# Toeplitz rows of the first two heads: from SBUF by one DMA a head, not from DRAM

**Profiler page.** How to read it: one execution, slowest core, us unless ns; L and a number is a source line. 1 busy time by engine, 2 the same in 40 slices (tenths; PEclk the granted TensorE clock), 3 DMA queues, 4 the chain that set the end, 5 groups by cost and what they waited for, 6 DMA issues and landing times.

```text
span 142.3 us, 2279 instructions
## 1 busy us (share of the span) xinstructions
PE 121.6 (85%) x628; PEld 77.8 (55%) x628; DVE 107.5 (76%) x229; ACT 68.0 (48%) x114; POOL 75.0 (53%) x80
## 2 busy tenths in 40 slices
PE   5979987969999998769797949999899979999740
PEld 5975553535554657653244415765666645776530
DVE  0585899998999999966975498997999854544610
ACT  4165349456995801334016964696387223234100
POOL 7399995876999997500067300044363445202250
PEclk9999999999999999965999999999999999999996
DMA  2789999999999900000612210001201220211010
GB/s 75 204 241 269 297 376 419 412 411 408 406 410 410 373 30 5 0 0 40 259 37 54 61 37 5 0 35 37 79 4 37 73 74 12 42 37 41 33 43 10
DMA packets 9632, 20.61 MB, mean 145 GB/s; under 512 B 1677, under 2 KB 5808, under 8 KB 9488
## 3 DMA queue, kind: packets, MB, share of 16 engines
q1 hardware_dynamic: 7488, 17.32, 33.2%
q0 software_dynamic: 1056, 2.51, 6.5%
q10 hardware_dynamic: 1072, 0.58, 1.8%
HBM read 18.26 MB, written 2.53 MB: 146 GB/s over the span
## 4 chain that ended last, share of the span: by engine, by line
DVE 39%; issue 19%; PE 13%; POOL 10%; DMA 9%; ACT 4%; DVEq 1%; ACTq 1%; POOLq 0%
DVE att L678 8%; POOL out_dram L394 7%; DVE store_w L816 6%; DVE ring L662 5%; DVE ring L668 4%; POOL xcs L385 3%; DMA store_w<-kpad_dram 3%; PE banks L963 3%; DMA xcs<-rows_dram,fetch 3%; DVE stats L603 3%; PE banks L965 2%; PE banks L964 2%; ACT store_w L495 2%; DVE ring L665 2%; DMA skip<-in_L_xattn_D_dram 2%
## 5 line engine op out<-in xcount | busy, mean ns | idle before, releaser
L1086 PE MATMUL banks<-store_w,ring 128*128 x264 | 47.0, 326 | 3.2 <-DVE ring L827 1.1
L357 POOL TENSOR_TENSOR ring<-kT 128x440 f32<-128x440 f32 x32 | 33.7, 1094 | 5.0 <-PE banks L965 2.6
L1086 PEld LDWEIGHTS banks<-store_w,ring 128*128 128x128 f16 x264 | 25.3, 98 | 18.8 <-issue 4.9
L495 ACT ACTIVATE store_w<-store_w 128x1024 f16<-128x1024 f32 x24 | 24.9, 1051 | 18.6 <-POOL store_w L364 10.1
L394 POOL DMA_INDIRECT out_dram<-ring,store x11 | 11.2, 1014 | 37.6 <-DVE ring L843 37.6
L385 POOL DMA_INDIRECT xcs<-rows_dram,fetch x11 | 12.9, 1172 | 17.4 <-DVE miss L791 12.7
L816 DVE SCALAR_TENSOR_TENSOR store_w<-store_w 128x1024 f16<-128x1024 f32 x17 | 20.5, 1213 | 1.2 <-ACT store_w L495 1.2
L678 DVE TENSOR_REDUCE att<-ring 128x128 f32<-128x1024 f32 x16 | 19.3, 1207 | 0.0
L364 POOL TENSOR_TENSOR store_w<-store_w 128x1024 f16<-128x1024 f32 x7 | 14.9, 2143 | 2.7 <-ACT store_w L495 2.7
L963 PE MATMUL banks<-ring,store_w 128*128 128x416 f32 x32 | 14.4, 530 | 2.2 <-DVE ring L668 1.6
L964 PE MATMUL banks<-ring,store_w 128*128 128x416 f32 x32 | 13.8, 512 | 0.0
(11 more groups left out here) (116 smaller groups left out, 156.7 us busy)
## 6 DMA issues: line engine op xcount, KB each, us to landing
store_w<-in_L_ffn_gate_w_dram SPq DMA_DIRECT2D x8, 512.0 KB, 13.4
store_w<-in_L_ffn_up_w_dram SPq DMA_DIRECT2D x8, 512.0 KB, 14.0
store_w<-in_L_ffn_down_w_dram SPq DMA_DIRECT2D x8, 512.0 KB, 14.8
store_w<-kpad_dram SPq DMA_DIRECT2D x3, 512.0 KB, 6.8
rows_dram<-xcs SPq DMA_DIRECT2D x1, 1036.0 KB, 3.9
xcs<-in_ctx_dram SPq DMA_DIRECT2D x8, 128.0 KB, 3.2
xcs<-in_x_dram SPq DMA_DIRECT2D x8, 128.0 KB, 3.2
store_w<-kpad_dram ACTq DMA_DIRECT2D x2, 256.0 KB, 5.1
```

The lines of the kernel that those rows point to most:

```text
L357: nc.gpsimd.tensor_tensor(kv[:, u, a].rearrange("p (r n) -> p r n", r=APART), strided(k, 0, [(0, APART), (1, FIRSTS * B)]), strided(k, 0, ...
L495: nc.scalar.activation(part(q, 0), whole(q), ACT.Copy, scale=1.0 if q in POOL_SPLITS else WSCALE).then_inc(high_made, 1)
L1086: mm = nc.tensor.matmul(out, x_parts[:, x_low, k * P:k * P + P], w.rearrange("p o n -> p (o n)"), start=first, stop=(k == chunks - 1 and x ...
```

**Timings so far.**

| | before |
|---|---|
| median of 3 runs | 144.05 us |
| all runs | 143.86, 144.05, 148.27 us |
| profiled execution | 144.12 us, span 142.3 us |
| TensorE busy | 121.6 us (85% of the span) |
| VectorE busy | 107.5 us (76%) |
| GpSimd busy | 75.0 us (53%) |
| ScalarE busy | 68.0 us (48%) |

**Task.**

```python
kv = einsum("bhil,bhjl->bijhl", k, v)              # k = v = ctx, 16 heads of 8 channels
y = irfft(rfft(kv, 2L) * rfft(ssm_kernel, 2L))[..., :L]      # causal convolution, one kernel a head
out = einsum("bijhl,bhil->bjhl", y + kv * D, layernorm(x))
x = x + tanh(g_xattn) * out
h = layernorm(x)
route = sigmoid(h @ router_w); e = argmax(route)
x = x + tanh(g_ffn) * max(route) * ((silu(h @ gate_w[e]) * (h @ up_w[e])) @ down_w[e])
```

**Change tried.** Heads 0 and 1 get a DMA each that reads the 128 shifted rows straight from the head's partition of `kpad` in SBUF, issued on ScalarE's queue right behind the store of `kpad` to DRAM and ahead of the load of the router's weights. The one DMA that read both heads from DRAM after the store had landed goes away. The other heads are read from DRAM as before. The convolutions of heads 0 and 1 wait until both DMAs have landed.

```diff
+        def shifted_rows(h):
+
+            row = kpad[h:h + 1, :]
+            return bass.AP(row.tensor, row.offset, [[row.ap[0][0], 1], [1, P], [1, L]])
+
...
             act.dma_start(kpad_dram, kpad[:, :]).then_inc(kpad_out, 16)
+            for h in range(TR // 2):
+                act.dma_start(toep[:, h, :], shifted_rows(h)).then_inc(toep_first, 16)
             act.dma_start(wr[:, :, :], router_w.rearrange("(p k) e -> p k e", k=KD)).then_inc(wr_in, 16)
             act.wait_ge(k_turned, 1)
             keep_heads(copy, K_BANK[0][0], kT, 0, TR // 2, kT_first)
             act.wait_ge(kpad_out, 16)
-            act.dma_start(toep[:, 0:TR // 2, :], toeplitz(0, TR // 2)).then_inc(toep_first, 16)
             act.dma_start(toep[:, TR // 2:TR, :], toeplitz(TR // 2, TR // 2)).then_inc(toep_in[0], 16)
...
             def convolve(h):
                 t, u, par = h // TR, h % TR, h % 2
-                pe.wait_ge(toep_first if h < TR // 2 else toep_in[t], 16)
+                if h < TR // 2:
+                    pe.wait_ge(toep_first, TR // 2 * 16)
+                else:
+                    pe.wait_ge(toep_in[t], 16)
```

**Predicted.** The prediction took the slow SBUF read of the first two heads' rows to delay the first convolution, and most of that to reach the end: 144.05 + 5.1 - 1 = 148.1 us, range 143.3 to 150.2.

**After the run.** Run time went up by 6.3%.

| | before | after |
|---|---|---|
| median | 143.98 us | 152.88 us |
| profiled span | 142.3 us | 150.8 us |
| ratio, 95% interval | | 1.0627, 1.0588 to 1.0665 |

The change made the kernel 8.9 us slower. The forecast was 148.1 us, with a range up to 150.2. All ratios and their intervals, also those further down, leave out executions in a slower state of the chip (among them the 148.27 us of the kernel before and one of the four of the last experiment, 152.25 us), while the medians take them in.

A forecast was written before the change was run, and what follows sets the result against it.

The forecast's parts named there:

- The slow source and its landing near 16 us: Head of run: one SBUF corner gives about 26 GB/s, so 262 KB take 10.0 us and land near 16 us.
- The first convolution starts 5 us late: TensorE's first convolution, at 10.93 us before, waits for both heads' rows; counted as 5.1 us in the sum.
- GpSimd's products begin up to 0.9 us later: Two issues of about 0.5 us each precede ScalarE's first key copy; products still feed the first convolution by about 9 us.
- 1 us is taken back later: After the late start, later waits shrink; 1 us is taken off the delay that reaches the end.
- The gain that the change was after: The 2.26 us DRAM round trip leaves the path, but the first convolution can start at most 0.6 us earlier.

The follow-up runs named there:

- the last experiment: Changed kernel with 15 for 4 and 10 for 6 idle TensorE products, router's weights loaded ahead of the two SBUF reads: 150.41 us, ratio 1.0435.

**Why the kernel became slower, and why the forecast fell short.**

**Main cause.** All 262 KB of the first two heads' rows come out of two neighbouring partitions of SBUF, one a DMA, and came at only 22 to 28 KB a microsecond: the last row landed at 16.1 us, while the first convolution had started at 10.93 before. With the same bytes in the same rows read from sixteen partitions into a spare tile, and the two heads read from DRAM as ever, they came at about 90 KB a microsecond from 7 to 8 us, against 28 in the changed kernel, and the kernel took 146.86 us; from four neighbouring partitions they came at 23 and it took 154.99 us (one execution each). So the same read is slow or fast by the partitions that it comes from. Whether neighbouring partitions share one limit is not shown, since with four of them only about four of the sixteen DMA engines carried the reads. The Trainium skill, "SBUF — State Buffer", section "Door 1: The DMA port swizzle", puts partitions 0 to 3 on one port and 0 to 15 on four. Both runs agree, with 23 and about 90 KB a microsecond, though the first would also fit the fewer engines.

**The slow source and its landing near 16 us: right, its size by a guess.** The forecast said that one corner of SBUF hands out a sixteenth of the core's best DMA rate, 26 GB/s, so that the rows land near 16 us; measured 16.1. Nothing measured before showed what such a read gives, and it was not one engine's share: about 14 of the sixteen engines worked on the reads at a time and together moved 28 KB a microsecond (7 to 8 us). The Trainium skill, "Advanced Engine Details and Errata", section "DMA Bandwidth Details", gives 27.2 GB/s a port, which lies within the 22 to 28 KB a microsecond.

**"The first convolution starts 5 us late": too small by 1.9 us.** It started 6.94 us late, at 17.87. The forecast said that the router's weights queue behind the rows, and gave that no time. They landed at 16.95, and the column sums that need them stand ahead of the first convolution in TensorE's order and took 1.02 us in place of 0.51. With the router's weights loaded ahead of the rows, and more idle products on TensorE, the convolution started at 16.18 us, right behind the rows, 5.25 us late: the forecast's term without what queued behind it.

**"GpSimd's products begin up to 0.9 us later": 3.3 us, without harm.** They began at 9.20 in place of 5.90: the forecast counted about 0.5 us for the issue of each read, but the issue of the router's weights behind them, which it left as it was (0.45 us), took 2.72, and only then did ScalarE copy the first keys. The two products that the first convolution needs were there by 11.3 us, long before its start.

**What failed most: the forecast had only a later start, and the first two heads' products also took longer.** From the start of the first convolution to VectorE's product of head 1 the kernel before took 4.50 us, the changed one 7.12: 2.62 us more. The reason lies in the granted clock. TensorE stood idle for 4.27 us until the second context rows landed, its granted clock went from 1.00 to 0.50 (1.2 GHz), and a pair of products took 1.39 us in place of 0.70 until about 22.4 us. The idle time came from the same reads: while they ran, the DMA engines counted as busy 83% of the time and moved 40 GB/s in place of 238, so the other queue's context rows came late too, and ScalarE stood still in issues of 2.72 and 4.79 us. A forecast that says "lands late" has to say as well what the waiting engine does to its clock.

**"1 us is taken back later": right in size, by luck.** 6.94 + 2.62 = 9.56 us at VectorE's product of head 1, of which 8.5 us are left in the spans of the same two executions (150.8 - 142.3), and 8.9 between the medians (152.88 - 143.98). The forecast named no wait that would shrink, so its 1 us was a guess. It had 5.1 - 1 = 4.1 us in all.

**How far the two missing terms are shown.** With both eased (the router's weights loaded ahead of the rows, and more idle products on TensorE) the kernel was 6.2 us slower than before (150.41 against 144.23) in place of 8.9. At VectorE's product of head 1 the excess was 5.25 us of start and 1.52 us of products, 6.77 in all. The idle products alone gave 152.25 us, which the intervals don't tell from the changed kernel, since TensorE idled again (2.56 and 0.83 us) before the convolutions and its clock fell once more. With the DMAs untouched, the stretch from the first convolution to VectorE's product of head 1 still fell from 7.12 to 6.16 us there. So the clock's 2.62 us are in the main read from the rows; no run had the late rows at full clock throughout.

**The gain that the change was after was small in any case.** The 2.26 us store to DRAM was on the chain, but TensorE waited only 0.61 us for the rows before, since the column sums ended at 10.32.

**To carry to other kernels.**

Before a DMA's source is moved from DRAM to SBUF, count the partitions that it reads, not only the bytes: many overlapping rows out of one partition came at 28 KB a microsecond here, out of sixteen at about 90. No run read a few partitions that lie far apart, so whether their number or their place decides stays open. A slow DMA also holds what stands behind it, in its own queue and in others, and the engines that issue them; give each of those a time in the sum. Where TensorE will idle behind such a wait, price the products that follow at half the clock as well: here 1.39 us a pair in place of 0.70.

**What the runs showed of the hardware.**

- The same 1 KB rows came out of SBUF at 28 KB a microsecond from one partition a DMA and at about 90 from sixteen (7 to 8 us), with about 14 and 11 DMA engines at work. From four neighbouring partitions they came at 23, with about 3 engines at work.
- A jammed queue stops the issuing engine: with the slow reads ahead of it one DMA issue took 4.79 us of ScalarE's time (0.66 before) and an issue of two on the other queue 5.75 us of SyncE's (1.24 before).
- DMA engines that count as busy can move little: 83% busy at 40 GB/s (6.4 to 11 us), 88% at 238 in the kernel before.
